# Attention of a two-part block: heads weighed in pairs, with the softmax sums in matmuls of their own

### What is the reference?

```python
def _L0_xcond_ref(q, k, v, k_length):
    ...
    s = SCALE * jnp.log(k_length.astype(jnp.float32))[:, None, None, None]
    attn = jnp.einsum('bhdq,bhdk->bhqk', qh, kh)
    attn = jax.nn.softmax(s * attn, axis=-1)
    out = jnp.einsum('bhqk,bhdk->bhdq', attn, vh)
    return out.reshape(b, hd, lq)
...
x = x + _L0_xcond_ref(_layernorm(x, axis=-1), ctx_2048, ctx_2048, itok_B_779_1933)
x = x + _L0_ffn_ref(_layernorm(x, axis=-1), ...)
```

### What was edited?

Two heads are weighed together, 64 columns of values each, the first into PSUM partitions 0 to 63 and the second into 64 to 127 of one tile `ps_o`. The sums leave that matmul: `sum_up` multiplies 32 columns of ones by each chunk of probabilities, into four groups of 32 PSUM partitions of `ps_d` (two heads, two chunks each, accumulated over two calls). VectorE turns `ps_d` once per pair, moves the halves with four copies of 32 partitions, adds them and goes on as before. Four buffers of probabilities replace two; the two new ones lie in `xt` and `x_rows`. The numerators are copied once per pair. The weighing, the normalization, the statistics of a tile, its turning and its store each run later by one step or more, and at the hand-over to the experts the remaining calls stand in a new order.

```diff
-    v_t = [sb(f"v_t{p}", [P, KC, 3, DH]) for p in range(2)]
-    probs = [sb(f"probs{p}", [P, KC, L]) for p in range(2)]
+    v_t = [sb(f"v_t{p}", [P, KC, 2, DH]) for p in range(2)]
+    probs = [[xt[:, :, (NT - KC) * P:NT * P], keep["x_rows"][:, :, :]],
+             [sb(f"probs{p}", [P, KC, L])[:, :, :] for p in range(2)]]
     numer = sb("numer", [P, L])
     sums_t = sb("sums_t", [P, L])
+    other_half = sb("other_half", [P, L // 32])
+    sum_col = sb("sum_col", [P, L // 32])
...
-    ps_o = [ctx.enter_context(nc.psum_tensor(f"ps_o{p}", [P, L], F32)) for p in range(2)]
+    ps_o = ctx.enter_context(nc.psum_tensor("ps_o", [P, L], F32))
+    ps_d = ctx.enter_context(nc.psum_tensor("ps_d", [P, L], F32))
...
-            later = within(i, 0, 3)
-            if later:
+            if within(i, 0, 3):
                 queries(i + 1, 1, calls)
+                calls += 1
+            if not isinstance(i, int) or i >= 2:
+                tile_sigma(i - 2, calls)
+                calls += 1
+            if within(i, 0, 4):
+                queries(i + 2, 0, calls)
             if isinstance(i, int) and i == 1:
                 pool.wait_ge(x1_landed, 32)
             if not isinstance(i, int) or 1 <= i < NT - 1:
                 add_attention(i - 1)
-            if within(i, 0, 4):
-                queries(i + 2, 0, calls + 1)
-            if not isinstance(i, int) or i >= 1:
-                tile_sigma(i - 1, calls + 2 if within(i, 0, 4) else calls + 1 if later else calls)
...
-        def exponents(i, p):
-            if not isinstance(i, int) or i >= 1:
-                act.wait_ge(pv_done, 2 * i + p - 1)
+        def exponents(i, p, b):
+            if not isinstance(i, int) or i >= 2:
+                act.wait_ge(pv_done, i - 1)
             for half in range(2):
                 c = slice(half * KC // 2, (half + 1) * KC // 2)
                 act.wait_ge(s_ready, 2 * (2 * i + p) + half + 1)
                 act.sem_inc(act_passed, 1)
-                nc.scalar.activation(probs[p][:, c, :], ps_s[:, c, :], ACT.Exp,
+                nc.scalar.activation(probs[b][p][:, c, :], ps_s[:, c, :], ACT.Exp,
                                      scale=s_pair[:, bass.ts(i, 1)]).then_inc(exp_done, 1)
 
-        def numerators(i, p):
-
-            act.wait_ge(pv_done, 2 * i + p + 1)
+        def numerators(i):
+
+            act.wait_ge(pv_done, i + 1)
             if not isinstance(i, int) or i >= 1:
                 act.wait_ge(attn_made, i)
-            rows = head_rows[p]
-            nc.scalar.activation(numer[rows, :], ps_o[p][rows, :], ACT.Copy).then_inc(numer_made, 1)
+            nc.scalar.activation(numer[:, :], ps_o[:, :], ACT.Copy).then_inc(numer_made, 1)
...
-        def turn_sums(i, p):
-
-
-            dve.wait_ge(pv_done, 2 * i + p + 1)
+        def turn_sums(i):
+
+            dve.wait_ge(pv_done, i + 1)
+            if not isinstance(i, int) or i >= 1:
+                dve.wait_ge(sums_added, i)
+                dve.wait_ge(halves_moved, 4 * i)
+            nc.vector.transpose(sums_t[:, :], ps_d[:, :]).then_inc(sums_turned, 1)
+
+        def normalize(i):
+
+            dve.wait_ge(sums_turned, i + 1)
+            halves = sums_t[:, :].rearrange("p (b c) -> p b c", c=32)
+            if not isinstance(i, int) or i >= 1:
+                dve.wait_ge(sums_added, i)
+            for j in range(4):
+                k = j ^ 1
+                nc.vector.tensor_copy(other_half[j * 32:(j + 1) * 32, :],
+                                      halves[k * 32:(k + 1) * 32, :, 0]).then_inc(halves_moved, 1)
+            dve.wait_ge(halves_moved, 4 * i + 4)
             if not isinstance(i, int) or i >= 1:
                 dve.wait_ge(recip_made, 2 * i - 1)
-            nc.vector.transpose(sums_t[head_rows[p], :], ps_o[p][head_rows[1 - p], :]).then_inc(sums_turned, 1)
-
-        def normalize(i):
-
-            dve.wait_ge(sums_turned, 2 * i + 2)
-            nc.vector.reciprocal(recip_col[:, :],
-                                 sums_t[:, :].rearrange("p (b c) -> p b c", c=32)[:, :, 0]).then_inc(recip_made, 1)
+            nc.vector.tensor_tensor(sum_col[:, :], halves[:, :, 0], other_half[:, :], ALU.add).then_inc(sums_added, 1)
+            dve.wait_ge(sums_added, i + 1)
+            if not isinstance(i, int) or i >= 1:
+                dve.wait_ge(recip_made, 2 * i)
+            nc.vector.reciprocal(recip_col[:, :], sum_col[:, :]).then_inc(recip_made, 1)
...
-            if within(i, p, -1):
-                turn_sums(*((i - 1, 1) if p == 0 else (i, 0)))
+            if p and within(i, p, -3):
+                turn_sums(i - 1)
             if within(i, p, 2):
                 take_max(i + 1, p, 0)
             if within(i, p, 3):
                 head_stats(*((i + 1, 1) if p == 0 else (i + 2, 0)))
             if within(i, p, 2):
                 take_max(i + 1, p, 1)
-            if p == 0 and within(i, p, -1):
+            if p and within(i, p, -3):
                 normalize(i - 1)
-            if p and within(i, p, -2):
-                tile_stats(i - 1)
-            if p and within(i, p, -7):
-                tile_turn(i - 3, 1 - b)
-            if p and within(i, p, 1):
-                values(i + 1, 1 - b, turns + b)
+            if p == 0 and within(i, p, -2):
+                values(i, b, turns)
+            if p == 0 and within(i, p, -4):
+                tile_stats(i - 2)
+            if p == 0 and within(i, p, -8):
+                tile_turn(i - 4, b)
...
-        def weigh_values(i, p, b, chunks):
-            for c in chunks:
-                if c == 0:
-                    pe.wait_ge(v_made, i + 1)
-                    if not isinstance(i, int) or i >= 1:
-                        pe.wait_ge(numer_made, 2 * i + p - 1)
-                        pe.wait_ge(sums_turned, 2 * i + p - 1)
-                    elif p:
-                        pe.wait_ge(gate_made, 1)
-                if c % 2 == 0:
-                    pe.wait_ge(exp_done, 2 * (2 * i + p) + c // 2 + 1)
-                last = nc.tensor.matmul(ps_o[p][:, :], v_t[b][:, c, p:p + 2, :], probs[p][:, c, :], start=c == 0,
-                                        stop=c == KC - 1)
-            if KC - 1 in chunks:
+        def weigh_values(i, b, c):
+
+            if c == 0:
+                pe.wait_ge(v_made, i + 1)
+                if not isinstance(i, int) or i >= 1:
+                    pe.wait_ge(numer_made, i)
+            if c % 2 == 0:
+                pe.wait_ge(exp_done, 4 * i + 3 + c // 2)
+            for p in range(2):
+                nc.tensor.matmul(ps_o[head_rows[p], :], v_t[b][:, c, p, :], probs[b][p][:, c, :], start=c == 0,
+                                 stop=c == KC - 1)
+
+        def sum_up(i, b, half):
+
+            if half == 0:
+                if not isinstance(i, int) or i >= 1:
+                    pe.wait_ge(sums_turned, i)
+                else:
+                    pe.wait_ge(gate_made, 1)
+            for p in range(2):
+                for j in range(2):
+                    at = (2 * p + j) * 32
+                    last = nc.tensor.matmul(ps_d[at:at + 32, :], ones_f[:, 0:32], probs[b][p][:, 2 * half + j, :],
+                                            start=half == 0, stop=half == 1)
+            if half:
                 last.then_inc(pv_done, 1)
 
-        def step(i, p, b, turns):
+        def step(i, p, b):
 
             following = (i, 1) if p == 0 else (i + 1, 0)
+            weighed = (i, b) if p else (i - 1, 1 - b)
+            some = p or not isinstance(i, int) or i >= 1
             if within(i, p, 1):
                 scores_high(*following)
             if within(i, p, 2):
                 max_scores(i + 1, p, 0)
             if within(i, p, 1):
                 scores_low(*following)
-            weigh_values(i, p, b, [0])
+            if some:
+                weigh_values(*weighed, 2 * (1 - p))
             if within(i, p, 2):
                 max_scores(i + 1, p, 1)
-            weigh_values(i, p, b, [1, 2, 3])
+            if some:
+                weigh_values(*weighed, 2 * (1 - p) + 1)
+                sum_up(*weighed, 1 - p)
...
+        for c in range(2, KC):
+            weigh_values(NT - 1, 1, c)
+        sum_up(NT - 1, 1, 1)
```

More of the change, by code:

```diff
@@ L182, in attention_block @@
     sums_turned = sem("sums_turned")
+    halves_moved = sem("halves_moved")
+    sums_added = sem("sums_added")
     recip_made = sem("recip_made")
@@ L270, in _ @@
             load_part(sp, weights, n, w, w_landed[n])
-        for i in range(4, 6):
-            load(i, i % 2)
-            store(i - 4, i % 2, i % 2)
+        load(4, 0)
+        load(5, 1)
+        store(0, 0, 0)
         with sp.Fori(1, (NT - 4) // 2) as k:
@@ L277, in _ @@
                 load(k * 2 + (4 + b), b)
-                store(k * 2 + b, b, b)
-        for t in range(NT - 4, NT - 2):
+                store(k * 2 + (b - 1), 1 - b, 1 - b)
+        for t in range(NT - 5, NT - 2):
             store(t, t % 2, t % 2)
@@ L363, in _ @@
         with pool.Fori(2, NT - 2) as i:
```

(68 more changed lines are left out.)

### What does the profiler show before the change?

One profiled execution on the slowest core, in us unless ns is written; L12 is line 12 of the kernel. 1 busy time (PEld: TensorE's weight loads), 2 busy tenths in 40 slices (PEclk: granted clock), 3 DMA queues, 4 the chain that ended last, 5 costly groups with the idle time before them and its releaser, 6 DMA issues.

```text
span 674.2 us, 13281 instructions
## 1 busy us (share of the span) xinstructions
PE 641.6 (95%) x3676; PEld 527.4 (78%) x3676; DVE 567.4 (84%) x923; ACT 398.9 (59%) x589; POOL 294.1 (44%) x408
## 2 busy tenths in 40 slices
PE   2799889999999998999999999999999999999997
PEld 1466556656666656998989999999999999999996
DVE  5378989999999985696799899899899899895897
ACT  4578868878878874323555655655665665663320
POOL 5367888778878732003224324423424423312000
PEclk9999999999999998899999999999999999999999
DMA  6467334444344411033799999999999999963892
GB/s 206 137 194 225 110 118 136 125 130 138 111 142 125 135 47 48 1 127 122 216 265 299 307 290 282 304 302 280 295 298 282 302 295 299 293 219 112 302 369 96
DMA packets 88542, 136.29 MB, mean 202 GB/s; under 512 B 10840, under 2 KB 48728, under 8 KB 88512
## 3 DMA queue, kind: packets, MB, share of 16 engines
q1 hardware_dynamic: 81152, 111.79, 54.3%
q0 software_dynamic: 7360, 24.12, 10.6%
HBM read 99.70 MB, written 20.97 MB: 179 GB/s over the span
## 4 chain that ended last, share of the span: by engine, by line
PE 60%; DVE 3%; ACT 1%; issue 1%; POOL 1%; POOLq 0%; ACTq 0%; DVEq 0%
PE ps_h L1519 13%; PE ps_h L1520 12%; PE ps_h L1521 12%; PE ps_y L1539 6%; PE ps_y L1540 6%; PE ps_y L1541 6%; PE ps_o L671 1%; PE ps_r L1564 1%; PE ps_r L1597 1%; DVE g_f L1199 0%; PE ps_max L627 0%; PE ps_s L647 0%; DVE g_lo L1208 0%; DVE xt L50 0%; PE ps_s L655 0%
## 5 line engine op out<-in xcount | busy, mean ns | idle before, releaser
L1519 PE MATMUL ps_h<-x_hi,w_hi 128*128 128x256 f32 x744 | 210.8, 283 | 0.4 <-DVE g_f L1199 0.4
L1520 PE MATMUL ps_h<-x_lo,w_hi 128*128 128x256 f32 x744 | 210.2, 283 | 0.0
L1521 PE MATMUL ps_h<-x_hi,w_lo 128*128 128x256 f32 x744 | 209.4, 281 | 0.0
L1519 PEld LDWEIGHTS ps_h<-x_hi,w_hi 128*128 128x128 f32 x744 | 134.5, 181 | 4.8 <-issue 3.1
L1520 PEld LDWEIGHTS ps_h<-x_lo,w_hi 128*128 128x128 f32 x744 | 134.3, 180 | 1.4
L1521 PEld LDWEIGHTS ps_h<-x_hi,w_lo 128*128 128x128 f32 x744 | 135.1, 182 | 0.0
L671 PE MATMUL ps_o<-probs,v_t 128*128 128x512 f32 x256 | 119.9, 592 | 0.0
L999 POOL DMA_INDIRECT ys<-y_sb,slots_out x46 | 51.7, 1123 | 106.2 <-ACT y_sb L1110 97.2
L509 DVE TENSOR_REDUCE qmax<-ps_max 128x2 fp32r<-128x1024 f32 x64 | 78.3, 1223 | 17.1 <-PE ps_max L627 15.3
L86 DVE TENSOR_TENSOR w_lo<-w_f,w_hi 128x1408 fp32r<-128x1408 f32 x50 | 80.0, 1639 | 1.3 <-ACT w_hi L75 1.3
L671 PEld LDWEIGHTS ps_o<-probs,v_t 128*128 128x128 f32 x256 | 48.7, 190 | 36.2 <-issue 31.7
(11 more groups left out here) (155 smaller groups left out, 1130.5 us busy)
## 6 DMA issues: line engine op xcount, KB each, us to landing
w_f<-in_L_ffn_w_dram SPq DMA_DIRECT2D x46, 704.0 KB, 4.4
w_f<-in_L_ffn_w_dram SPq DMA_DIRECT2D x23, 512.0 KB, 4.8
xt<-x_rows SPq DMA_DIRECT2D x176, 64.0 KB
xd<-in_x_dram SPq DMA_DIRECT2D x64, 128.0 KB, 2.6
kd<-in_ctx_dram SPq DMA_DIRECT2D x64, 128.0 KB, 2.7
w_f<-in_L_ffn_w_dram SPq DMA_DIRECT2D x23, 192.0 KB, 5.8
k_rows<-in_ctx_dram SPq DMA_DIRECT2D x64, 64.0 KB, 2.0
x<-in_x_dram SPq DMA_DIRECT2D x2, 2048.0 KB, 10.7
```

What stands on the lines that cost most here:

```text
L1519: nc.tensor.matmul(acc, hi[:, c, cols], x_hi[b][:, c, :], start=c == 0, stop=False)
L1520: nc.tensor.matmul(acc, hi[:, c, cols], x_lo[b][:, c, :], start=False, stop=False)
L1521: last = nc.tensor.matmul(acc, lo[:, c, cols], x_hi[b][:, c, :], start=False, stop=c == KC - 1)
```

### How long did it take before?

| | before |
|---|---|
| median of three runs | 674.46 us |
| the profiled execution, its own time | 675.98 us |
| its span | 674.2 us |
| mean granted TensorE clock | 0.991 |
| PE busy | 641.6 us (95%) |
| DVE busy | 567.4 us (84%) |
| ACT busy | 398.9 us (59%) |
| POOL busy | 294.1 us (44%) |

### What was expected?

TensorE and VectorE were taken to limit the steady attention almost together, VectorE letting no TensorE gain through. 674.5 us plus 3 for VectorE's pairs plus 3 before the experts gave about 680 us, range 666 to 716.

### Faster or slower?

The kernel now needs 3.5% more time.

| | before | after |
|---|---|---|
| median of four runs each | 675.35 us | 699.65 us (693.91 to 701.99) |
| ratio | | 1.035, 95% interval 1.0314 to 1.0386 |
| the profiled execution, its own time | 675.98 us | 693.91 us |
| its span | 674.2 us | 692.2 us |
| mean granted TensorE clock | 0.991 | 0.979 |

The change costs 24.3 us. The profiled execution of after is the shortest of its four, so the traces hold 18.0 us of that; the other three have no trace, and what makes them longer stays open.

A forecast was written before the change was run, and what follows sets the result against it.

The forecast's parts named there:

- the right side: Whole kernel: slower by over 0.3%, chance 0.55; faster by over 0.3% had 0.31, within 0.3% 0.14.
- column tiles that overlap badly: Weighing on TensorE: neighbours overlap badly, 11 slots a step in place of 8, 2.6 us more per pair, near 716 us.
- VectorE would not let a gain through: VectorE per pair: saves a 0.71 us turning, gains copies and addition of 0.9 us; plus 0.2 us, 3 us over 16 pairs.
- That it may fall otherwise now: Multiplication to attn, 1.57 us against an estimated 0.6: may escape its slow form; with full overlap, near 667 us.
- both worries about overlap: Weighing on TensorE: only neighbours overlap, 16 slots or more and no gain; or badly, 11 slots a step, near 716 us.
- two engines were named: Steady attention: TensorE and VectorE limit almost together, busy 38.73 and 37.42 of 40 us.
- The hand-over to the experts: End of attention: last pair weighed a step later, with its sums; about 3 us more before experts start, some 7 slots.
- the sum: Whole kernel: 674.5 us plus 3 for VectorE over 16 pairs plus 3 before the experts, about 680 us.

### Why the forecast had the right side and too small a size

The forecast was 680 us from 674.5, and the kernel came to 699.65: slower, and inside the range of 666 to 716, but 24.3 us slower where 5.5 were forecast. The main cause of the outcome is VectorE's work on the sums, four copies and an addition per pair: with these alone left out (and so half of each sum) the kernel took 681.42 us, 18.2 us less, and with the copies made twice it took 728.19. With one of ScalarE's operations (the one that makes `k_h1`) later in both kernels, leaving the copies and the addition out won 12.9 us (695.72 to 682.79), so their price is 13 to 18 us by the medians; the two traces, of the shortest execution of the one and the longest of the other, show 8.1. Without them 6.1 us of the loss remain, which no run takes apart. In the trace of that kernel, 9.9 us longer than the one of before, 4.1 lie in the pairs from 55 to 113 us, 2.6 in the steady ones and 2.4 from there to the experts' first `ps_y`.

That the time fell inside the range is in part luck: the top of the range, 716 us, stood for column tiles that overlap badly, and they overlap fully. Nothing in the forecast gave VectorE's work a price that leads to 700.

**VectorE would not let a gain through: right, but mis-sized, and this is the step that failed.** The forecast took the copies and the addition at 182 ns each, 0.9 us per pair, against 0.71 us for a turning of the sums saved, and so plus 0.2 us. The four copies took 1.76 us, 441 ns each in the mean, and the addition 0.49 us in the mean, together 2.3 us; a pair grew from 14.23 to 15.01 us, 0.8 us. It would have been more, had the multiplication to attn not come down from 1572 to 1198 ns in the mean. The size of the copies is not their own: where GpSimd is idle, near the end of the attention, four of them take 0.76 us, which is the forecast's price.

```profile
270.87 0.76 DVE L532 COPY other_half<-sums_t 32x16 f32<-32x16 f32 x4
```

In the pair at 151 us three of the four took 164 to 185 ns and the last, from 151.90 us on, 1152 ns, while GpSimd ran this:

```profile
151.73 1.29 POOL L321 TENSOR_TENSOR k_hl<-kd,k_hl 64x512 fp32r<-64x512 f32 x1
```

The last copy ends as GpSimd's operation ends, at 153.0 us, and in each pair from 115 to 250 us one of the four copies is held in this way, for 1.15 to 1.25 us. The Trainium skill, in "SBUF — State Buffer", section "Who interferes with whom", says that a copy in a two-port mode and a GpSimd operation use one shared pair of ports, and that the second to issue is blocked until the first is done; by that rule, the trace agrees, with 0.16 us for a free copy and 1.15 for a blocked one; the mode of a copy is in no trace. The forecast had seen that something slows the multiplication to attn (1.57 us, where it expected 0.6), but did not look for it in GpSimd and did not ask the same of the new copies. The multiplication takes 0.69 us where GpSimd is idle and 1.55 in the pair at 151 us, where GpSimd's `q_lo` runs beside it until 155.4 us. That it may fall otherwise now, as the forecast had it, came true in part.

**The column tiles: both worries about overlap were wrong, and so was the gain.** The forecast counted 5.3 us of weighing per pair with full overlap, 1.7 us less than before, and feared an overlap of neighbours only, with up to 11 slots a step. The overlap is full: eight records of sums on four tiles take 1.06 us, where eight in a row at 0.44 us would take 3.5. The Trainium skill, in "TensorE: Matmul & The Clock Gate", section "Measured speedup vs the span model", gives 2.38 times for three column tiles of 32; this trace has 3.5 over 1.06, about 3.3 times, for four, in float32, and no run here has three. But a step of TensorE without its waits fell only from 6.97 to 6.76 us, 0.4 us a pair in place of 1.7 (the step of the changed kernel from 145.00 us to 152.13 takes 7.13 us with one wait of 0.37). Each of the three groups of narrow matmuls in a step costs about 0.13 us over its two slots of 0.44 (1.0 us from start to start, where two slots make 0.88), 0.4 us of the 0.66 a step that are missing; the rest stays open. A `max_scores` between two narrow groups holds TensorE 0.66 us before the next start, no longer than between full-width ones before (0.69 and 0.78). The Trainium skill, in "TensorEngine Tiling (Array Packing)", section "Key Properties", says that a change of the tiling mode drains TensorE; the 0.13 us a group may be that, and no run separates them from other costs of narrow matmuls.

**What bounds the steady attention: two engines were named, and there was a third.** TensorE (38.73 of 40 us) and VectorE (37.42) were named by their busy time. GpSimd was busy 31.57 of 40 us and left out, but in the kernel before it waited for no other engine in 120 us; what looked like room is the time between its own dependent operations. It showed only when VectorE was relieved: without the copies and the addition of the sums a pair stayed at 14.49 us. With GpSimd's addition to x1 moved to VectorE as well, a pair fell to 14.13 us and the kernel to 677.42. So with the copies on it VectorE fills a pair of 15.0 us, GpSimd alone one of 14.5, and TensorE without its waits needs two steps of 6.76 us, 13.5: what the change frees on TensorE can't be had. That GpSimd also sets the pair of the kernel before is read from its waits, and no run tests it.

**The hand-over to the experts: right.** About 3 us were forecast; from the last `scores_low` to the first matmul of the experts it was 9.75 us before and 12.31 after, 2.6 more, and 3.5 up to the first `ps_y` of the experts' products.

**What the sum left out.** In the pairs from 55 to 115 us, where VectorE also splits the weights, the loss is 6.3 us in seven steps, or three and a half pairs (54.3 to 60.6), more than twice the rate of the steady part (7.2 us in about ten pairs). TensorE waits there for VectorE's maxima up to 3.27 us at a time:

```profile
76.60 1.19 PE L644 MATMUL ps_max<-k_hl,q_hi 128*128 128x512 f32 x2 [2.39 <-DVE qmax L513]
...
95.44 0.73 PE L644 MATMUL ps_max<-k_hl,q_hi 128*128 128x512 f32 x2 [3.27 <-DVE qmax L513]
```

The granted clock then goes to half, 1.2 GHz of 2.4, for part of the time, which it never did in this stretch before (1.00 in the mean, 0.94 after). In the windows of 5 us in which these waits end it stands at 0.66 and 0.68 (the columns are window, length, PE, PEld, DVE, ACT and POOL busy, granted clock, DMA share, GB/s):

```profile
75.00:80.00 5.00, 3.40 (x10) 0.98 (x14) 4.41 (x7) 1.53 (x3) 3.49 (x5) 0.66 0.33 88
...
95.00:100.00 5.00, 4.56 (x19) 1.47 (x20) 4.69 (x9) 1.48 (x3) 2.89 (x5) 0.68 0.15 52
```

Here the clock adds to the waits: two `max_scores` took 1.19 us in place of 0.70, and a group of sums 1.94 in place of 1.06.

```profile
97.36 1.94 PE L699 MATMUL ps_d<-probs,ones_f 128*32 128x512 f32 x8
```

What it is worth was not isolated, but the other traces bear on it. In the same stretch the kernels without the copies took 58.3 us at a mean clock of 0.88 (the copies and the addition just left out), 56.2 at 0.91 (the same, with `k_h1` made later), 54.9 at 1.00 (sums in two tiles of 64 ones) and 54.8 at 1.00 (without the copies, the addition to x1 on VectorE). So a kernel can lose up to 4 of these 6.3 us without any copies, and those that lost them had a lower clock.

### What carries over to other kernels?

A small operation's price is that of its neighbourhood: before four tiny copies go onto a full VectorE, look at which GpSimd operation will run beside them, and price one of them as that operation's length (1.15 to 1.25 us beside 1.29 here). Column tiles overlap in full, but here only 0.4 us a pair of the 1.7 us counted came off TensorE, as the groups of narrow matmuls have costs of their own; and if the results come out in pieces, the engine that joins them must have room; two tiles of 64 ones, which need no joining, take TensorE 1.89 us a step in place of 1.06 and were 16.4 us faster here. And an engine that is busy 79% of the time, as GpSimd here, can be a limit: read what it waits for, and if that is only itself, suspect it, and move an operation off it to see (0.36 us a pair here).

### What did the runs show of the hardware?

Float32 matmuls, which leave two records each in this kernel, overlap on column tiles: eight records on four tiles in 1.06 us, four on two tiles in about 1.0. A copy of 32 x 16 elements on VectorE takes 0.16 us alone and 1.15 us beside a GpSimd operation of 1.29 us; on ScalarE the same copy took 0.23 us in the mean.
